# A Mamba block and a gated MLP in one launch: the last tile of each token group in halves, with transposes inside expert units

**Trace summary.** The page is one execution under the profiler, slowest core; times in us unless marked ns, Lnnn a source line. Parts: engine busy times, 40 slices in busy tenths (PEclk is TensorE's granted clock), DMA queues, the critical chain, the costliest instruction groups (busy, mean ns, idle before and its releaser), DMA issues.

```text
span 1738.3 us, 19711 instructions; the slowest of 8 cores (1731.5 to 1738.3 us)
## 1 busy us (share of the span) xinstructions
PE 1644.7 (95%) x7648; PEld 748.6 (43%) x7648; DVE 506.7 (29%) x684; ACT 285.7 (16%) x458; POOL 98.4 (6%) x156
## 2 busy tenths in 40 slices
PE   5585999899999999999999999999999999999996
PEld 3133434444444444444444444444444444444442
DVE  3777687201311131022102212103111310231036
ACT  0467733400010000000000000000000000000035
POOL 2030130000000000000000000000000000000000
PEclk9687999999999999999999999999999999999998
DMA  9936685653253335425443697334443253337234
GB/s 151 195 94 149 140 148 123 147 94 73 49 98 73 73 63 104 76 49 96 74 79 61 102 170 121 73 73 73 88 82 73 49 97 73 73 82 136 73 121 170
DMA packets 24186, 171.32 MB, mean 99 GB/s; under 512 B 4448, under 2 KB 4576, under 8 KB 7328
## 3 DMA queue, kind: packets, MB, share of 16 engines
q0 software_dynamic: 17632, 135.01, 44.4%
q1 hardware_dynamic: 6464, 35.05, 5.7%
HBM read 288.28 MB, written 16.78 MB: 175 GB/s over the span
## 4 chain that ended last, share of the span: by engine, by line
PE 91%; DVE 3%; issue 3%; ACT 2%; DMA 1%; POOL 0%; DVEq 0%; ACTq 0%; SPq 0%; POOLq 0%
PE big L554 56%; PE big L575 28%; PE big L500 1%; PE big L412 1%; PE big L404 1%; DVE s_xs L1171 1%; PE big L423 1%; PE big L478 1%; DMA s_o<-ones 1%; PE big L489 1%; DVE s_dBu L1162 0%; PE big L518 0%; ACT s_z4T L859 0%; ACT s_junk L835 0%; PE big L585 0%
## 5 line engine op out<-in xcount | busy, mean ns | idle before, releaser
L554 PE MATMUL big<-s_z4T,s_gubuf 128*128 128x512 bf16 x4608 | 1007.0, 380 | 5.1 <-ACT s_z4T L859 5.1
L554 PEld LDWEIGHTS big<-s_z4T,s_gubuf 128*128 128x128 bf16 x4608 | 450.9, 98 | 554.7 <-issue 18.9
L575 PE MATMUL big<-s_wdbuf,s_h 128*128 128x512 bf16 x2304 | 502.0, 380 | 0.0
L575 PEld LDWEIGHTS big<-s_wdbuf,s_h 128*128 128x128 bf16 x2304 | 225.8, 98 | 274.8 <-issue 4.4
L1253 DVE TENSOR_TENSOR s_h<-big,s_gs 128x512 bf16<-128x512 f32 x136 | 94.0, 691 | 823.0 <-PE big L554 822.4
L1058 ACT ACTIVATE s_gs<-big 128x512 bf16<-128x512 f32 x133 | 79.4, 597 | 1243.2 <-PE big L554 1243.1
L1278 DVE TENSOR_TENSOR s_facc<-big,s_facc 128x1024 f32<-128x1024 f32 x96 | 117.6, 1225 | 218.2 <-PE big L575 218.2
L1508 POOL DMA_DIRECT2D s_gubuf<-Wgu x80 | 42.6, 533 | 927.1 <-PE big L554 918.2
L1171 DVE TENSOR_TENSOR_SCAN s_xs<-s_dA,s_state,s_dBu 128x512 f32<-128x512 f32 x36 | 47.6, 1322 | 8.1 <-DVE s_dBu L1162 7.2
L818 ACT ACTIVATE s_dA<-big,s_A 128x512 f32<-128x512 f32 x48 | 32.9, 685 | 45.3 <-PE big L478 30.0
L1511 POOL DMA_DIRECT2D s_wdbuf<-Wdn x20 | 10.8, 538 | 462.9 <-PE big L575 439.9
(11 more groups left out here) (179 smaller groups left out, 520.9 us busy)
## 6 DMA issues: line engine op xcount, KB each, us to landing
s_gubuf<-Wgu POOLq DMA_DIRECT2D x80, 1024.0 KB, 9.2
s_wdbuf<-Wdn POOLq DMA_DIRECT2D x20, 2048.0 KB, 15.9
s_xcb<-xTc POOLq DMA_DIRECT2D x16, 512.0 KB, 20.2
s_x2e<-x_stash SPq DMA_DIRECT2D x8, 1024.0 KB, 6.5
out<-s_x2e SPq DMA_DIRECT2D x7, 1024.0 KB, 4.1
x_stash<-s_mrA SPq DMA_DIRECT2D x6, 1024.0 KB, 12.8
s_xtA<-xtok SPq DMA_DIRECT2D x4, 1024.0 KB, 11.3
s_xtB<-xtok SPq DMA_DIRECT2D x4, 1024.0 KB, 7.8
```

The costliest lines, as they stand in the source:

```text
L554: m = e.matmul(slot[q_of(n)][:, 512 * up:512 * up + 512], gubuf[L % NGR][:, 2048 * up + 128 * kk:2048 * up + 128 * kk + 128], z4T[g][:, 51 ...
L575: m = e.matmul(slot[q_of(n)][:, 512 * b:512 * b + 512], h_sb[g][:, 512 * k + 128 * (tt % 4):512 * k + 128 * (tt % 4) + 128], wdbuf[G % 2][ ...
```

**Timings so far.**

- time, median of 3 runs: 1742.7 us
- profiled execution: time; span of its slowest core: 1739.85 us; 1738.3 us
- TensorE busy: 1644.7 us (95%)
- VectorE, ScalarE, GpSimd busy: 506.7, 285.7, 98.4 us
- chain that ended last: TensorE 91%, VectorE 3%, issue 3%, ScalarE 2%, DMA 1%
- gate and up matmuls (L554); down matmuls (L575): 1007.0 us; 502.0 us
- TensorE busy, 130 to 170 us; 300 to 330 us: 24.06 of 40 us; 22.95 of 30 us

**Task.**

```python
x = x + layernorm(mamba(layernorm(x)))     # per token, 2048 features
#   mamba: in_proj to 96 channels, conv of width 3, silu, selective scan, out_proj, + residual
x = x + layernorm(moe(layernorm(x)))
#   moe: shared MLP 2048 -> 8192 -> 2048 plus one routed MLP 2048 -> 1024 -> 2048,
#   the routed one weighted per token by the softmax of the two best of eight router logits
def _mlp(x, gw, uw, dw):
    g = x @ gw.T
    u = x @ uw.T
    return g * sigmoid(g) * u @ dw.T
```

**Patch.**

- The last tile of each group (3 and 7) is summed (`x2`), squared (`sq4`), normalized (`z_of`), transposed and copied out in two halves. A unit that needs it starts with the first half and waits for the second before its ninth gate matmul; tile 3's second half is copied by VectorE (`turned_b3`).
- `z_of` takes the negative mean and the scale, (x + ns) * r, instead of x * r + b; ScalarE's small product for b is gone.
- Out projections of tiles 0 and 1 alternate between two PSUM slots (`p_slot`), and the units' slots are swapped (`q_of`).
- Convolution and sigmoid of chunk 2 move to the head of group 0's tiles; statistics and normalization of chunk 3 (`stat1`, `stat2`, `var`, `xp`, `r1`) move behind its last tile.
- In pass 1 the transposes of tiles 6 and 7 stand between the gate and the up matmuls of units 1 and 2, and VectorE's and ScalarE's orders are changed to match.

The diff, without the declarations of semaphores and columns:

```diff
@@ -359,12 +360,18 @@
         return p - 2 if p == BP + 1 and g == 0 else p - 1
 
     def q_of(n):
-        return n % 2 if n < 18 else (n - 18) % 4
+        return (n + 1) % 2 if n < 18 else (1, 0, 2, 3)[(n - 18) % 4]
 
     def prev_of(n):
         return n - 2 if n < 20 else n - 4
 
     NEX = 19
+
+    def p_slot(tt, c2):
+        return 2 if tt >= 4 else 1 if tt < 2 and c2 else 3
+
+    def ends_group(tt):
+        return tt % 4 == 3
     GU_UNITS = [u_gu(p, k, g) for p in range(NP) for k, g in gu_order(p)]
     N0R = base(2)
 
@@ -502,7 +509,7 @@
 
         def out_half(tt, c2):
             i = 2 * tt + c2
-            q = 3 if tt < 4 else 2
+            q = p_slot(tt, c2)
             if i == 0:
                 e.wait_ge(k_late, 48)
                 e.wait_ge(v_y, 1)
@@ -511,6 +518,11 @@
                 e.wait_ge(v_y, 2)
                 e.wait_ge(a_dA, 48)
                 e.wait_ge(v_dbu, 48)
+            elif i == 1:
+                e.wait_ge(v_V, 3)
+                e.wait_ge(a_C, 1)
+            elif i < 5:
+                e.wait_ge(v_mr, i - 1)
             else:
                 e.wait_ge(v_mr, i)
             o = 128 * (tt % 4)
@@ -521,13 +533,15 @@
 
         def turn(tt):
             q = 1 if tt < 4 else 3
-            e.wait_ge(v_z, tt + 1)
+            e.wait_ge(v_za if ends_group(tt) else v_z, tt // 4 + 1 if ends_group(tt) else tt + 1)
             if tt == 0:
-                e.wait_ge(v_V, 3)
-                e.wait_ge(a_C, 1)
-            else:
-                e.wait_ge(a_zT, tt)
+                e.wait_ge(v_mr, 4)
+            elif tt != 4:
+                e.wait_ge(a_zT, tt - tt // 4)
             for k in range(KC):
+                if ends_group(tt) and k == 8:
+                    m.then_inc(p_zTa, 1)
+                    e.wait_ge(v_z, tt + 1)
                 m = e.transpose(slotT[q][:, 128 * k:128 * k + 128], zt[tt % 2][:, 128 * k:128 * k + 128],
                                 identbf[:])
             m.then_inc(p_zT, 1)
@@ -537,13 +551,16 @@
             L = 8 * p + k
             e.wait_ge(d_gu[L % NGR], 16 * (L // NGR + 1))
             if n == 0:
-                e.wait_ge(a_zT, 4)
+                e.wait_ge(a_zT, 3)
+                e.wait_ge(a_zTa, 1)
+            elif n == 1:
                 e.wait_ge(v_xp, 4)
                 e.wait_ge(a_t1, 4)
             elif n >= 2:
                 e.wait_ge(v_ev, prev_of(n) + 1)
-            if n == 19:
-                e.wait_ge(a_zT, 8)
+            if n == NEX:
+                e.wait_ge(a_zT, 6)
+                e.wait_ge(a_zTa, 2)
             elif n == N0R + 3:
                 e.wait_ge(v_rt, 1)
 
@@ -551,6 +568,10 @@
             n = u_gu(p, k, g)
             L = 8 * p + k
             for kk in range(lo, hi):
+                if kk == 8 and not up and n == 0:
+                    e.wait_ge(v_zTb, 1)
+                elif kk == 8 and not up and n == NEX:
+                    e.wait_ge(a_zT, 7)
                 m = e.matmul(slot[q_of(n)][:, 512 * up:512 * up + 512],
                              gubuf[L % NGR][:, 2048 * up + 128 * kk:2048 * up + 128 * kk + 128],
                              z4T[g][:, 512 * kk:512 * kk + 512], start=(kk == 0), stop=(kk == KC - 1))
@@ -632,15 +653,20 @@
         y_sum(1, 10)
         y_sum(1, 11)
         out_half(0, 0)
-        for i in range(6):
-            out_half((i + 1) // 2, (i + 1) % 2)
-            ip_part(3, 2 * i)
-            ip_part(3, 2 * i + 1)
+        out_half(0, 1)
+        out_half(1, 0)
+        ip_part(3, 0)
+        out_half(1, 1)
+        ip_part(3, 1)
+        ip_part(3, 2)
+        for i in range(3):
+            out_half(2 + i // 2, i % 2)
+            for t in range(3 + 3 * i, 6 + 3 * i):
+                ip_part(3, t)
         turn(0)
         out_half(3, 1)
         turn(1)
         turn(2)
-        r1(1)
         turn(3)
 
         def between(k, i):
@@ -648,6 +674,8 @@
                 xproj(2)
             elif k == 0 and i == 6:
                 dtproj(2)
+            elif k == 0 and i == 5:
+                r1(1)
             elif k == 1 and i == 0:
                 sel_b(2)
             elif k == 1 and (i == 5 or i == 7):
@@ -695,10 +723,11 @@
         out_half(7, 1)
         gu_mm(1, 0, 0, 1, 0, KC)
         turn(5)
-        gu(1, 1, 0)
-        turn(6)
-        gu(1, 2, 0)
-        turn(7)
+        for k in range(1, 3):
+            gu_open(1, k, 0)
+            gu_mm(1, k, 0, 0, 0, KC)
+            turn(5 + k)
+            gu_mm(1, k, 0, 1, 0, KC)
         for p in range(1, NP):
             for k, g in gu_order(p):
                 if p == 1 and g == 0 and k < 3:
@@ -824,12 +853,23 @@
                 e.wait_ge(a_q3, i)
             if tt:
                 e.wait_ge(a_q4, tt if c2 else tt - 1)
+            if tt == 4:
+                e.wait_ge(a_q4a, 1)
             e.activation(junk[:, 0:1024], mr(tt)[:, 1024 * c2:1024 * c2 + 1024], AF.Square,
                          accum_out=col(C_Q3B if c2 else C_Q3, tt)).then_inc(a_q3, 1)
 
         def sq4(tt):
+            if ends_group(tt):
+                e.wait_ge(v_x2a, tt // 4 + 1)
+                e.wait_ge(a_q3, 2 * tt + 2)
+                e.wait_ge(a_q4, tt)
+                e.activation(junk[:, 0:1024], mr(tt)[:, 0:1024], AF.Square, accum_out=col(C_Q4, tt)).then_inc(a_q4a, 1)
+                e.wait_ge(v_x2, tt + 1)
+                e.activation(junk[:, 1024:2048], mr(tt)[:, 1024:2048], AF.Square,
+                             accum_out=col(C_Q4B, tt)).then_inc(a_q4, 1)
+                return
             e.wait_ge(v_x2, tt + 1)
-            e.wait_ge(a_q3, 2 * tt + 3 if tt != 7 and tt != 3 else 2 * tt + 2)
+            e.wait_ge(a_q3, 2 * tt + 3)
             if tt:
                 e.wait_ge(a_q4, tt)
             e.activation(junk[:], mr(tt)[:], AF.Square, accum_out=col(C_Q4, tt)).then_inc(a_q4, 1)
@@ -845,20 +885,25 @@
             e.activation(col(C_DD, tt), col(C_EX, tt), AF.Ln, scale=INV_D, bias=EPS).then_inc(a_r4, 1)
             e.wait_ge(a_r4, 2 * tt + 1)
             e.activation(col(C_R4, tt), col(C_DD, tt), AF.Exp, scale=-0.5).then_inc(a_r4, 1)
-            e.wait_ge(a_r4, 2 * tt + 2)
-            e.activation(col(C_B4, tt), col(C_NS4, tt), AF.Copy, scale=col(C_R4, tt)).then_inc(a_b4, 1)
 
         def turned(tt):
             g = tt // 4
+            zg = z4T[g].rearrange("p (k t) -> p k t", t=512)[:, :, 128 * (tt % 4):128 * (tt % 4) + 128]
+            ps = slotT[1 if g == 0 else 3].rearrange("p (k t) -> p k t", t=128)
+            if ends_group(tt):
+                e.wait_ge(p_zTa, g + 1)
+                e.activation(zg[:, 0:8, :], ps[:, 0:8, :], AF.Copy).then_inc(a_zTa, 1)
+                if g:
+                    e.wait_ge(p_zT, tt + 1)
+                    e.activation(zg[:, 8:16, :], ps[:, 8:16, :], AF.Copy).then_inc(a_zT, 1)
+                return
             e.wait_ge(p_zT, tt + 1)
             if tt == 0:
                 e.wait_ge(p_sq, 16)
             elif tt == 4:
                 e.wait_ge(p_y, 24)
                 e.wait_ge(v_st, 48)
-            e.activation(z4T[g].rearrange("p (k t) -> p k t", t=512)[:, :, 128 * (tt % 4):128 * (tt % 4) + 128],
-                         slotT[1 if g == 0 else 3].rearrange("p (k t) -> p k t", t=128),
-                         AF.Copy).then_inc(a_zT, 1)
+            e.activation(zg, ps, AF.Copy).then_inc(a_zT, 1)
 
         def silu_a(G, n):
             e.wait_ge(p_g, G + 1)
@@ -942,30 +987,32 @@
         sq3(0, 1)
         for i in range(3):
             r3(i)
-            if i == 2:
+            if i == 0:
+                sig_a(2)
+            elif i == 2:
                 turned(0)
             sq3(i + 1, 0)
+            if i == 0:
+                sig_b(2)
             sq4(i)
             sq3(i + 1, 1)
             r4(i)
         r3(3)
         turned(1)
-        stat1(3)
         sq4(3)
         r4(3)
         turned(2)
+        turned(3)
+        ubf(2)
+        stat1(3)
+        dbc(2)
         stat2(3)
-        turned(3)
-        sig_a(2)
-        sig_b(2)
-        r1(1)
-        ubf(2)
-        dbc(2)
         silu_a(0, 0)
         silu_b(0)
         silu_c(0)
         soft1(2)
         soft2(2)
+        r1(1)
         b_rows(2)
         sig_a(3)
         sig_b(3)
@@ -1027,18 +1074,18 @@
         sq3(7, 0)
         turned(4)
         sq4(6)
+        sq3(7, 1)
         silu_a(8, 16)
-        sq3(7, 1)
         r4(6)
+        r3(7)
         silu_b(8)
         silu_c(8)
         turned(5)
-        r3(7)
+        sq4(7)
         silu_a(9, 17)
-        sq4(7)
+        r4(7)
         silu_b(9)
         silu_c(9)
-        r4(7)
         turned(6)
         silu_a(10, 18)
         silu_b(10)
@@ -1065,6 +1112,7 @@
             if tt or c2:
                 e.wait_ge(a_q5, 2 * tt + c2)
             else:
+                e.wait_ge(a_q4a, 2)
                 e.wait_ge(a_q4, NTT)
             o = 2048 * (tt % 4) + 1024 * c2
             e.activation(junk[:, 0:1024], facc[tt // 4][:, o:o + 1024],
@@ -1214,24 +1262,50 @@
 
```

(61 more changed lines are left out.)

**Effect.** New time over old: 0.9944, so faster.

The changed kernel takes 1732.7 us (median of 4 runs) beside 1742.6 us for the kernel before on the same chip: a ratio of 0.9944, 95% interval 0.9924 to 0.9963, so 6 to 13 us less.

The account below looks back on a forecast made before the run. The prediction took TensorE as the bound, at 90% or more of every slice behind the two joins, so time won there reaches the end. 3 us and 4 us made 7 us, 0.4%, for 1736 us, range 1730 to 1743.

Parts of the forecast that it names:

- first join: Before group 0's first expert unit: 1 us from moving chunk 2's convolution, 2 us from starting at half; sum 3 us.
- second join: Group 1's last tiles, pass 1: of three waits, 7.05 us together, transposes inside units can hide two; sum 4 us.
- counter-term: At tile 6's transpose, now 3.5 us earlier in TensorE's order: its wait should grow to about 3 to 4 us.
- strongest case for the other side: End of first pass: chunk 3's scan starts later, TensorE waits for its sums, second join gains nothing; about 1745 us.

**Why the prediction was right, and where it was not.**

The forecast was 1736 us, 0.4% faster, in a range of 1730 to 1743, as the sum of 3 us at the first join (group 0's last tile ahead of the first expert unit) and 4 us at the second (group 1's last tiles, in pass 1). Measured: 1732.7 us beside 1742.6, ratio 0.9944 with an interval of 0.9924 to 0.9963. That time won in TensorE's waits ahead of the expert units reaches the end was right: from the first down projection of pass 1, behind the second join, to the end every core of all eight kernels profiled takes 1316.3 to 1319.2 us. The reason given for it, TensorE at 90% or more in every slice of the page behind the two places, holds but for two slices: the one with the second join (8 tenths) and the last (6). Both terms were mis-sized, in opposite directions, and the second was put down to the wrong part of the change. The first join gave 0.9 us instead of 3, and 1.3 behind it; the second gave 5.5 instead of 4, and 2.6 behind it. That the sum of 7 us came near the 9.9 measured is partly luck.

**The main cause** is the order of ScalarE's and VectorE's queues in pass 1, where group 1's last tiles are finished. Before, tile 6's normalization and tile 7's statistics stood in VectorE's queue behind the gate products of two units, which waited for ScalarE; and in ScalarE's queue a part of the second unit's gate function stood behind tile 7's squares, which waited 1.9 us for VectorE. A kernel with only group 0's part of the change took 1739.7 us (ratio to before 0.9989, interval 0.9979 to 0.9998). The new orders of the two queues, added alone, took it to 1733.1 us (0.9954, 0.9939 to 0.9969): 6.6 us of the roughly 10, or 6.1 by the ratios. Within a core (medians) 4.6 us fell away ahead of the first unit over tile 7, and 2.4 behind it, where the matmuls no longer ran at the lower clock. Halving tile 7 (with the normalization that saves a ScalarE step), added alone, took it to 1736.7 us, and both together to 1730.8. In these three kernels the transposes of tiles 6 and 7 stand between whole units, as before. VectorE's waits show the mechanism (engine, tile and line, releaser: us in total, times, longest), on the slowest core from 285 to 325 us; before:

```profile
DVE s_gs L1245 <- ACT s_ey L881: 7.7, 2, 4.1
```

And after:

```profile
DVE s_gs L1319 <- ACT s_ey L926: 5.7, 1, 5.7
```

Before, VectorE stood twice, 7.7 us, at the gate product of a unit, waiting for ScalarE's silu, with tile 6's normalization and tile 7's sum behind the first wait, and tile 7's last statistics and normalization behind the second. (A third wait, 3.1 us, came when the tiles were done.) After, it stands there once, when the tiles are done and nothing urgent is behind it. The waits go with the orders: with the new orders alone there is one, 2.9 us, and with the halves alone there are three, 9.2 us. In "Perfetto Trace Analysis", section "Tensor Engine Instruction (MATMUL, LD_WEIGHTS)", the Trainium skill calls the queues of these two engines strict first in, first out; the trace agrees, for nothing behind those waits ran before they ended. Which of the two queues' orders counts more was not tried.

**The second join, forecast 4 us.** It gave 5.5 us up to the first unit over tile 7 (about 4.8 on cores whose loads were in time). The step said that transposes inside a unit hide the last two of three waits, because half a unit covers the copy. They need not stand there: with the transposes put back between whole units and all else as changed, the stretch from tile 4's transpose to the first unit over tile 7 was 26.3 us, with them inside units 27.5, and before the change 32.9 (medians over the cores); the time was 1730.8 us. Of the last two waits only 0.8 us came back. The counter-term, a wait of 3 to 4 us at tile 6's transpose for standing earlier, was there, 2.5 to 3.8 us; it was over 3 us on the three cores on which the rows of tile 7 came late from memory, which the forecast did not look at.

**What was left out: the clock.** Before, on the slowest core, the first unit over tile 7 began at a granted clock of 0.50, behind waits of 2.56 and 2.75 us, and the stretch from there to the next down projection took 92.4 us (median over the cores). After, it took 89.8, with no wait inside it either time. That is 2.6 us on top of the 5.5 us that the join itself gave; the sum of waits alone could not show it. On the three cores with the longest wait at tile 6, 1.4 to 1.7 us of matmuls at the lower clock were lost again inside the join.

**The first join, forecast 3 us.** It gave 0.9 us, from VectorE's write of group 0's scan output to the first unit (45.2 to 44.4 us). The part that was read from the rows came true: from tile 3's sum to the first unit the chain took 13.0 us before (160.34 to 173.35) and 10.4 after (160.33 to 170.68), 2.7 us less. How much of that is the moved convolution and how much the halves was not tried. But tile 3's sum started 1.8 us later, counted from the scan output. The change had also respread the out projections and chunk 3's input projections. Tile 0's transpose stands behind the last of these in both kernels, and they now ended later (the transpose came 25.3 us after the scan output instead of 23.4, medians); so ScalarE stood 3.35 us at its copy of tile 0, and tile 2's and 3's squares, behind it in the queue, came late. With six of the input projections moved up into an idle stretch of TensorE, and nothing else changed, ScalarE's wait was gone, the stretch took 41.3 us instead of 44.4, and the kernel 1729.7 us. The forecast had looked at the end of the chain only and had not gone through the order of the queues at its head.

**Behind the first join** 1.3 us came that nobody had counted: the stretch from the first down projection of pass 0 to tile 4's transpose fell from 36.6 to 35.3 us. The first down projection itself took 5.5 us before and 4.2 after; the next ones, at a granted clock of 1.00, take 3.62. It comes with the first join's part (35.4 with that part alone, 36.6 with the second join's alone). Ahead of it TensorE waits twice for the scan's sums in both kernels, 1.4 and then 1.7 us before, 1.7 and then 1.4 after. Why the clock recovers earlier was not tried and stays open.

**The strongest case for the other side** was a later scan, with TensorE waiting for its sums at the end of pass 0 and the second join gaining nothing, for 1745 us. It did not come: the stretch from the first unit to the first down projection is 85.8 us before and 85.6 after. It did not shrink either, though the first 16 matmuls of the unit took 4.3 us instead of 5.7. That points to the scan as what sets its length, with the waits of 1.4 and 1.7 us for its last sums at the end of it in both kernels.

**What to carry to other kernels.**

Before splitting a tile to shorten a join, read what stands in front of its small steps in the queues of the other engines: an instruction that waits for later data, placed ahead of them, cost more here (6.6 us) than the whole-tile granularity (3.0 us). A load that comes late can be such an instruction's data too (0.7 us late, 2.5 us longer here). When a wait ahead of dense matmuls is priced, add what the matmuls behind it lose while the granted clock is still low (2.6 us here for two waits close together). And when the tail of a chain is shortened, look at the queue orders at its head too, for the tail's gain can be given back there (1.8 of 2.7 us).

**What the runs showed of the hardware that was not expected.**

A single wait of 2.12 us left the granted clock at 1.00, as did one of 2.46 us on four cores of the changed kernel; one of 3.26 us was followed by windows of the profile (5 us each) at 0.89 and 0.77; and two of 1.72 and 2.51 us, with only a transpose between them, by a window at 0.50. So the length of the longest wait alone did not decide. Nor was one wait always followed by the same: with group 1's part of the change alone, a wait of 2.7 us at tile 6 was followed by a window at 0.66 on one core and at 1.00 on another, and with the input projections moved up one core had 0.66 behind a wait of 2.46 us. The eight cores also differ in when they reach group 0's tiles, by 4 to 7 us within a profile (121.7 to 129.5 us over all kernels here), though they run the same program; the slowest core of a run is mostly one that is late there, which is why the span of one core was no good measure of a change of a few microseconds, and stretches within a core were a better one.
